# A transformer block on 8 cores: the first mixes, ten blank products and the k weights in two loads

## The chip, the cores and the metric

The kernel runs on all 8 cores of one Trainium2 chip. Each core works alone on its share of the batch, with the same program and the same weights; no core sends anything to another. A core has TensorE (PE in the profile, with its weight loads as PEld), VectorE (DVE), ScalarE (ACT), GpSimd (POOL) and SyncE (SP, which here only issues transfers), each with its own stream of instructions, and 16 DMA engines between them. Streams wait for one another through semaphores. The metric is the device time of the slowest core in microseconds; before the change it is 149.99 us, the median of 3 runs (149.65 to 150.09).

## The reference

The input x is 32 sequences of 512 tokens with 256 channels in fp32, so each core has four sequences ("batches" below). The block is a macaron: half a feed-forward step, attention, half a feed-forward step again, each behind a layer normalisation and added to the stream.

```
x = x + 0.5 * ffn(layernorm(x), W_r, W_k, W_v, mu_r, mu_k)
x = x + attn(layernorm(x), Wq, Wk, Wv, Wo, bo)
x = x + 0.5 * ffn(layernorm(x), W_r, W_k, W_v, mu_r, mu_k)

ffn(z):  z_prev = z shifted down by one token (first row zero)
         xr = mu_r*z + (1-mu_r)*z_prev ;  xk = mu_k*z + (1-mu_k)*z_prev
         out = sigmoid(xr @ W_r.T) * (square(relu(xk @ W_k.T)) @ W_v.T)
attn(z): 16 heads of 16 channels; the energies of two heads a, b are summed over all tokens,
         softmax over b, and the values of the heads are mixed by it; then @ Wo + bo
```

What matters here is the very beginning: the layer normalisation of a batch (mean and variance of each token, its reciprocal root, the normalised tokens), their transposition to channels by tokens, the mix of each token with the one before it, and the first product with W_k.

## The kernel before, in words

**Tiles.** A batch is four tiles of 128 tokens by 256 channels (T = 4), loaded in two halves of two tiles. After transposition it is two chunks of 128 channels by 512 tokens (N = 2). Weights lie as 128 partitions by two chunks by 256.

**Precision.** Products run on pairs: a value is split into a high part (rounded by ScalarE or VectorE, `mix_high`, `split_high`) and a low part (the difference, `mix_low`, `split_low`), and each product is high by high, high by low and low by high. TensorE's `k_high(q, c)` are four products of 512 columns for chunk c of pass q, `k_low(q)` the four with the mix's low part. There are eight passes (four batches, first and second feed-forward), numbered q = 0 to 7.

**Order.** Nothing plans the work at run time. Each engine's stream is a list written by hand (lines 303 to 320 for SP, 526 to 549 for TensorE, 675 to 703 for ScalarE, 876 to 909 for VectorE, 932 to 942 for GpSimd) and is run in that order; an instruction that waits holds up all that stand behind it on its engine. PSUM is four buffers handed from use to use by the table at line 208.

**The beginning, step by step.**
- SP issues the first half of x's first batch (line 303); ScalarE issues its second half, the identity and mu (lines 675 to 677). SP then waits until the first half has landed (line 304) before it issues the k weights, x's second batch in two halves, the other feed-forward weights, and so on.
- TensorE starts with 21 blank products (`warm`, line 524: a zero tile times itself into a buffer that nobody reads). A call of `warm` gives two instructions, as fp32 products do.
- VectorE reads the statistics of the first batch (`first_stats`), makes mean and variance (`moments`), GpSimd the reciprocal root and the shift (`root`, lines 918 to 930), and VectorE and ScalarE normalise the tiles. TensorE transposes them (`turn_f`, through line 328) and does 8 blank products more.
- ScalarE copies the transposed chunks scaled by mu (`scale`, line 596), VectorE adds the shifted part (`mix_prev`, line 771), ScalarE rounds that (`mix_high`, line 605), VectorE makes its low part (`mix_low`, line 250), and TensorE runs `k_high(0, 0)`, `k_high(0, 1)` and `k_low(0)`.
- In VectorE's list (lines 877 to 879) the statistics of both halves of the second batch, `stats("1", 1, 0)` and `stats("1", 1, 1)`, stand ahead of the two `mix_prev(0, "k", c)`; each waits for the load of its half (line 715). `moments("1", 1)` follows the mixes. From these moments GpSimd makes the second batch's root and shift, and ScalarE normalises its first two tiles (`normalize_f(1, 0)`, line 567), which stand in its list ahead of the rounding of the r mixes, the rectifier `relu(0)`, the squares and the second batch's scaled copies.
- `split_high("fk")` on ScalarE waits for the k weights (line 558) and makes their high part; GpSimd makes the low part (line 275).

Of the kernel before, what the change touches and what calls it, by code (L numbers as in the profile page):

```python
# [60 lines left out]
def macaron(nc, x, f_wk, f_wr, f_wv, wk, wo, wq, wv, mu_in, bo_in, masks, out):  # L61
    B, S, C = x.shape
    T = S // P
    N = C // P
# [16 lines left out]
    with ExitStack() as ctx:  # L81
# [4 lines left out]
        def signal(name, per=1):  # L86
            return Signal(ctx.enter_context(nc.semaphore(name)), per)
# [11 lines left out]
        raw, WH, WL = {}, {}, {}  # L99
# [56 lines left out]


        ident_in, constants_in, mu_in_done = signal("ident_in", 16), signal("constants_in", 16), signal("mu_in_done", 16)
        weight_in = {w: signal(f"weight_in_{w}", 16) for w in ("fk", "fr", "fv", "k", "o", "q", "v")}
        bo_in_done = signal("bo_in_done", 16)  # L160
        x_in = [signal(f"x_in{b}", 16) for b in range(2 * B)]
        x_stored = signal("x_stored", 16)
# [135 lines left out]
        @block.sync  # L298
        def _(sp):
            def load_weight(w, src, dst):  # L300
                sp.dma_start(dst[:, :, :], src).then_inc(weight_in[w].sem, 16)

            load_x(sp, 0, 0)
            sp.wait_ge(*x_in[0].at(0))
            load_weight("fk", f_wk, raw["fk"])
            load_x(sp, 1, 0); load_x(sp, 1, 1)
            load_weight("fr", f_wr, raw["fr"]); load_weight("fv", f_wv, raw["fv"])
            load_x(sp, 2, 0); load_x(sp, 2, 1)
            load_weight("k", wk, raw["k"])
            sp.dma_start(constants[:, P:2 * P + H], masks[:, P:2 * P + H]).then_inc(constants_in.sem, 16)  # L310
            load_x(sp, 3, 0); load_x(sp, 3, 1)
            load_weight("q", wq, wq_d); load_weight("v", wv, wv_d); load_weight("o", wo, raw["o"])
            sp.dma_start(bo_all[:, :], bo_in).then_inc(bo_in_done.sem, 16)

            for b in range(B):
                q = pass_of("2", b)
                for h, part in enumerate(PARTS[q]):
                    sp.wait_ge(*shared_at(added, ADD_BY, 2 * q + h))
                    sp.dma_start(out_t[b][:, part, :], res[b][:, part, :]).then_inc(x_stored.sem, 16)
            sp.wait_ge(x_stored.sem, 16 * sum(len(PARTS[pass_of("2", b)]) for b in range(B)))  # L320

        @block.tensor
        def _(pe):
# [49 lines left out]
            def turn_f(q, c):  # L373
                ps, freed = PSUM["turn_f", q]
                if freed:
                    pe.wait_ge(*freed)
                turn(ps, z_f[q % 2], lambda h, k: first_at(2 * h + k) if q == 0 else shared_at(zf_made, NORM_BY, 2 * q - 2 + h, k), c).then_inc(zt_done.sem, 1)
# [148 lines left out]
            pe.wait_ge(blank_set.sem, 1)  # L526
            warm(21)
            pe.wait_ge(ident_in.sem, 16)
            turn_f(0, 0); turn_f(0, 1); warm(8); k_high(0, 0); k_high(0, 1); k_low(0); turn_f(1, 0); turn_f(1, 1)
            r_high(0, 0); r_high(0, 1); r_low(0); v_high(0, 0); v_high(0, 1); v_low(0, 0); v_low(0, 1); k_high(1, 0)  # L530
            k_high(1, 1); k_low(1); turn_f(2, 0); turn_f(2, 1); r_high(1, 0); r_high(1, 1); r_low(1); v_high(1, 0)
            gram(0); v_high(1, 1); v_low(1, 0); turn_corner(0); v_low(1, 1); turn_a(0); gram_wk(0); k_high(2, 0)
# [19 lines left out]
        def _(act):  # L552
# [2 lines left out]

            def split_high(w):

                act.wait_ge(*weight_in[w].at(0))
                act.activation(WH[w][:, :, :], raw[w][:, :, :], ACT.Copy).then_inc(w_high_made[w].sem, 1)

            def normalize_first():
# [144 lines left out]
        def _(dve):  # L706
# [168 lines left out]

            dve.memset(minus_half[:, :], -0.5).then_inc(halves_set.sem, 1)
            first_stats(0); first_stats(1); first_stats(2); moments("1", 0); normalize_first(); one_less_mu()
            stats("1", 1, 0); stats("1", 1, 1); mix_prev(0, "k", 0); mix_prev(0, "k", 1); moments("1", 1)
            mix_low(dve, 0, "k"); mix_prev(0, "r", 0); mix_prev(0, "r", 1); normalize_f(1, 1); stats("1", 2, 0)
            stats("1", 2, 1); stats("1", 3, 0); moments("1", 2); split_low(dve, "fv"); mix_prev(1, "k", 0)  # L880
            mix_prev(1, "k", 1); act_low(dve, 0); mix_low(dve, 1, "k"); apply_gate(0, 0); apply_gate(0, 1)
# [103 lines left out]
```

## Time and profile before

The rows come from one execution under the profiler, with the times of its eight cores.

| what | value |
|---|---|
| time of the three timed runs | 150.09, 149.99, 149.65 us |
| time of the profiled execution | 150.21 us |
| span of its slowest core, core 4 | 148.6 us |
| spans of cores 0 to 7 | 146.7, 145.5, 145.5, 146.9, 148.6, 145.7, 146.9, 145.6 us |
| mean granted clock of TensorE, core 4 | 0.986 |
| busy on core 4: PE, DVE, ACT, POOL | 139.7, 122.3, 97.0, 81.5 us |
| chain that ended last, core 4 | PE 84%, DMA 7%, ACT 3%, DVE 2%, issue 2% |
| loads of x issued by SP | 7 of 256 KB, 7.5 us to landing in the median |
| load of the k weights | 1 of 256 KB, 4.6 us to landing |

A timeline row gives start and length in us, engine, line, operation, what it writes and reads, the count, and in brackets the idle time of the engine just ahead with what ended it. A span runs from the first to the last instruction of a core; the time of an execution is longer than the span by what lies around it.

### The profile page before, as it was taken

What the parts mean: (1) busy time and instruction counts of PE and PEld (TensorE: products, weight loads), DVE (VectorE), ACT (ScalarE), POOL (GpSimd) and SP (SyncE); (2) the same over time, 40 slices, a digit from 0 to 9 for tenths busy, and PEclk for the clock granted to TensorE, in tenths of its full rate; (3) what the DMA queues carried; (4) which work ended last, traced back from release to release, by engine and by line L of the source; (5) the groups of instructions that cost most, each with busy time, mean ns of one, the idle gap of its engine ahead of it and who ended that gap; (6) DMA issues with size and microseconds to landing.
All of it is one profiled execution on the core that took longest, in us unless ns stands there. A gap on an engine that the chain in (4) does not pass through costs nothing.

```text
span 148.6 us, 3691 instructions; the slowest of 8 cores (145.5 to 148.6 us)
## 1 busy us (share of the span) xinstructions
PE 139.7 (94%) x1022; PEld 131.6 (89%) x1022; DVE 122.3 (82%) x288; ACT 97.0 (65%) x165; POOL 81.5 (55%) x89
## 2 busy tenths in 40 slices
PE   6954998999999999999999999999999999999991
PEld 6943898899989999998999998999999999889990
DVE  0556988989997999779998979599697999999943
ACT  2144989999778997108696356549860969589620
POOL 1051792639895420981319957550499379905293
PEclk9999599999999999999999999999999999999999
DMA  2699930000000000000000000000000000231025
GB/s 77 143 220 297 277 125 2 0 0 4 2 0 0 7 0 0 0 4 2 0 0 7 0 0 4 0 0 0 4 2 2 0 4 2 82 130 47 28 83 199
DMA packets 5986, 6.52 MB, mean 44 GB/s; under 512 B 592, under 2 KB 5072, under 8 KB 5968
## 3 DMA queue, kind: packets, MB, share of 16 engines
q1 hardware_dynamic: 5408, 5.97, 13.5%
q10 hardware_dynamic: 560, 0.33, 0.7%
q8 instruction: 9, 0.15, 0.4%
q14 instruction: 9, 0.07, 0.1%
HBM read 4.20 MB, written 2.10 MB: 42 GB/s over the span
## 4 chain that ended last, share of the span: by engine, by line
PE 84%; DMA 7%; ACT 3%; DVE 2%; issue 2%; SPq 1%; DVEq 0%; ACTq 0%
PE ps_a L351 12%; PE ps_d L365 10%; PE ps_c L351 9%; PE ps_c L359 8%; PE ps_d L435 7%; DMA res<-in_x 7%; PE ps_a L359 6%; PE ps_c L501 5%; PE ps_b L336 5%; PE ps_c L336 5%; PE ps_b L328 4%; PE ps_b L342 2%; PE ps_c L342 2%; PE ps_a L328 2%; PE ps_b L351 1%
## 5 line engine op out<-in xcount | busy, mean ns | idle before, releaser
L259 POOL TENSOR_TENSOR act_l<-act_k,act_h 128x512 fp32r<-128x512 f32 x8 | 10.2, 1297 | 15.4 <-ACT act_k L623 15.4
L293 POOL TENSOR_TENSOR res<-res,gate 128x512 f32<-128x512 f32 (+1 forms) x12 | 14.5, 1221 | 7.5 <-DVE gate L792 7.4
L567 ACT ACTIVATE z_f<-res,shift,rstd 128x256 f32<-128x256 f32 x21 | 11.2, 599 | 5.8 <-POOL shift L930 5.8
L721 DVE BATCH_NORM_STATS2 stats<-res 128x6 f32<-128x256 f32 x28 | 10.1, 413 | 2.3 <-DMA res<-in_x 1.8
L435 PE MATMUL ps_d<-z_a 128*128 128x256 f32 (+1 forms) x64 | 11.2, 328 | 0.0
L435 PEld LDWEIGHTS ps_d<-z_a 128*128 128x128 f32 x64 | 10.0, 191 | 1.0 <-issue 0.2
L250 POOL TENSOR_TENSOR mix1k_l<-mix1k,mix1k_h 128x512 fp32r<-128x512 f32 x4 | 5.5, 1378 | 8.1 <-ACT mix1k_h L605 8.1
L328 PE MATMUL ps_b<-constants,z_f 128*128 128x128 f32 x56 | 8.4, 278 | 1.5 <-DVE z_f L747 1.5
L524 PE MATMUL ps_d<-blank 128*128 128x128 f32 x58 | 8.4, 313 | 1.4 <-POOL blank L932 1.4
L524 PEld LDWEIGHTS ps_d<-blank 128*128 128x128 f32 x58 | 8.2, 228 | 1.4 <-issue 1.4
L926 POOL TENSOR_TENSOR rstd<-var,minus_half 128x4 f32<-128x4 f32 x8 | 9.2, 1144 | 0.2
L328 PEld LDWEIGHTS ps_b<-constants,z_f 128*128 128x128 f32 x56 | 6.7, 142 | 2.5 <-issue 2.2
L924 POOL TENSOR_SCALAR neg_mean<-mean_var 128x4 f32<-128x4 f32 x8 | 1.8, 229 | 12.3 <-DVE mean_var L737 6.2
L620 ACT ACTIVATE act_h<-act_k 128x1024 fp32r<-128x1024 f32 x8 | 8.5, 1058 | 0.1
L623 ACT ACTIVATE act_k<-act_k 128x1024 f32<-128x1024 f32 x8 | 8.5, 1056 | 0.0
L250 POOL TENSOR_TENSOR mix1r_l<-mix1r,mix1r_h 128x512 fp32r<-128x512 f32 x4 | 5.1, 1292 | 5.4 <-DVE mix1r L771 5.4
L351 PE MATMUL ps_a<-w_fv_h,act_h 128*128 128x256 f32 x32 | 8.1, 285 | 0.0
L501 PE MATMUL ps_c<-mixed_v_h,zt_h 128*128 128x256 f32 x32 | 8.0, 290 | 0.0
L250 POOL TENSOR_TENSOR mix0k_l<-mix0k,mix0k_h 128x512 fp32r<-128x512 f32 x6 | 7.7, 1295 | 0.6 <-ACT mix0k_h L605 0.6
L351 PE MATMUL ps_a<-w_fv_l,act_h 128*128 128x256 f32 x32 | 8.0, 282 | 0.0
L250 POOL TENSOR_TENSOR mix0r_l<-mix0r,mix0r_h 128x512 fp32r<-128x512 f32 x6 | 7.9, 1331 | 0.2 <-ACT mix0r_h L605 0.2
L501 PE MATMUL ps_c<-mixed_v_h,zt_l 128*128 128x256 f32 x32 | 7.8, 281 | 0.0
(222 smaller groups left out, 519.1 us busy)
## 6 DMA issues: line engine op xcount, KB each, us to landing
res<-in_x SPq DMA_DIRECT2D x7, 256.0 KB, 7.5
out<-res SPq DMA_DIRECT2D x6, 256.0 KB, 2.2
out<-res SPq DMA_DIRECT2D x4, 128.0 KB, 1.7
res<-in_x ACTq DMA_DIRECT2D x1, 256.0 KB, 4.1
w_fk<-in_f_wk SPq DMA_DIRECT2D x1, 256.0 KB, 4.6
w_fr<-in_f_wr SPq DMA_DIRECT2D x1, 256.0 KB, 6.9
w_fv<-in_f_wv SPq DMA_DIRECT2D x1, 256.0 KB, 7.1
w_k<-in_wk SPq DMA_DIRECT2D x1, 256.0 KB, 7.2
```

Source lines behind the costliest of these rows:

```text
L250: done = eng.tensor_tensor(mix_l[s][j][:, part, :], mix[s][j][:, part, :], mix_h[s][j][:, part, :].bitcast(F32), ALU.subtract)
L259: done = eng.tensor_tensor(act_l[s][:, part, :], act_k[s][:, part, :], act_h[s][:, part, :].bitcast(F32), ALU.subtract)
L293: eng.tensor_tensor(stream, stream, gate[q % 2][:, part, :], ALU.add).then_inc(added[ADD_BY[2 * q + h]].sem, 1)
L328: done = pe.transpose(ps[:, c * S + t * P:c * S + (t + 1) * P], z[:, t, c * P:(c + 1) * P], ident)
L336: pe.matmul(chan(ps)[:, d, :], wp[:, c, d * P:(d + 1) * P], src_h[:, c, :], start=(c == 0 and k == 0), stop=False, skip_group_check=True)
L351: pe.matmul(tok(ps)[:, t, :], src_h[:, c, t * P:(t + 1) * P], wp[:, c, :], start=(t % 2 == 0 and c == 0 and k == 0), stop=False, skip_grou ...
L359: done = pe.matmul(tok(ps)[:, t, :], src_l[:, c, t * P:(t + 1) * P], w_h[:, c, :], start=False, stop=(c == N - 1), skip_group_check=True)
L365: done = pe.matmul(out, lhs, rhs, start=(start and i == 0), stop=(stop and i == len(terms) - 1), skip_group_check=True)
L435: done = pe.matmul(out, za[:, columns.start:columns.start + P], za[:, columns], start=(t == 0 and columns.start == 0), stop=(t == T - 1), ...
L501: pe.matmul(tok(ps)[:, t, :], z[:, c, t * P:(t + 1) * P], mixed_v_h[:, c, :], start=(t % 2 == 0 and c == 0 and k == 0), stop=False, skip_g ...
L524: pe.matmul(ps_d[:, 0:P], blank[:, :], blank[:, :], start=True, stop=True)
L567: act.activation(z[:, t, :], res[b][:, t, :], ACT.Identity, scale=rstd[n, b][:, t:t + 1], bias=shift[n, b][:, t:t + 1]).then_inc(made.sem, 1)
```

## The change

Three edits. SP loads the k weights of the feed-forward in two transfers, one for each chunk, with a semaphore each; the first is issued right behind the first half of x, ahead of SP's wait for it, the second behind that wait. ScalarE's split of these weights waits for both. TensorE runs ten blank products for eight ahead of the first k product. And on VectorE the two first mixes move from behind the second batch's statistics to between those of its first and its second half.

```
-        weight_in = {w: signal(f"weight_in_{w}", 16) for w in ("fk", "fr", "fv", "k", "o", "q", "v")}
+        weight_in = {w: signal(f"weight_in_{w}", 16) for w in ("fr", "fv", "k", "o", "q", "v")}
+        fk_in = [signal(f"fk_in{c}", 16) for c in range(N)]
...
             load_x(sp, 0, 0)
-            sp.wait_ge(*x_in[0].at(0))
-            load_weight("fk", f_wk, raw["fk"])
+            for c in range(N):
+                if c == 1:
+                    sp.wait_ge(*x_in[0].at(0))
+                sp.dma_start(raw["fk"][:, c, :], f_wk[:, c, :]).then_inc(fk_in[c].sem, 16)
             load_x(sp, 1, 0); load_x(sp, 1, 1)
...
-            turn_f(0, 0); turn_f(0, 1); warm(8); k_high(0, 0); k_high(0, 1); k_low(0); turn_f(1, 0); turn_f(1, 1)
+            turn_f(0, 0); turn_f(0, 1); warm(10); k_high(0, 0); k_high(0, 1); k_low(0); turn_f(1, 0); turn_f(1, 1)
...
-                act.wait_ge(*weight_in[w].at(0))
+                for done in fk_in if w == "fk" else [weight_in[w]]:
+                    act.wait_ge(*done.at(0))
...
-            stats("1", 1, 0); stats("1", 1, 1); mix_prev(0, "k", 0); mix_prev(0, "k", 1); moments("1", 1)
+            stats("1", 1, 0); mix_prev(0, "k", 0); mix_prev(0, "k", 1); stats("1", 1, 1); moments("1", 1)
```

## Rows read from the trace of the kernel before

**Rows 1.** Cores 1, 3 and 4: span from first to last instruction, mean granted clock.
```profile
core 1: 145.5 us, clock 0.998
...
core 3: 146.9 us, clock 1.000
core 4: 148.6 us, clock 0.986
```

**Rows 2.** Chain of waits of core 4: start, length, what.
```profile
5.66 6.73 DMA res<-in_x
```

**Rows 3.** Timeline of VectorE on core 4: statistics of both batches, first mixes.
```profile
4.82 0.76 DVE L727 BATCH_NORM_STATS2 stats<-res 128x6 f32<-128x256 f32 x2 [3.63 <-DMA res<-in_x]
...
10.23 0.75 DVE L721 BATCH_NORM_STATS2 stats<-res 128x6 f32<-128x256 f32 x2 [0.35 <-DMA res<-in_x]
12.48 0.75 DVE L721 BATCH_NORM_STATS2 stats<-res 128x6 f32<-128x256 f32 x2 [1.49 <-DMA res<-in_x]
13.15 1.39 DVE L771 SCALAR_TENSOR_TENSOR mix0k<-ps_b,one_minus_mu,mix0k 128x511 f32<-128x511 f32 x2
```

**Rows 4.** Timelines of TensorE, first k products: core 4 (passes 0, 1), core 1 (pass 1).
```profile
14.86 0.77 PE L336 MATMUL ps_c<-mix0k_h,w_fk_h 128*128 128x512 f32 x1 [2.19 <-ACT mix0k_h L605]
...
26.61 0.40 PE L336 MATMUL ps_a<-mix1k_h,w_fk_h 128*128 128x512 f32 x1
...
23.54 0.39 PE L336 MATMUL ps_a<-mix1k_h,w_fk_h 128*128 128x512 f32 x1
```

**Rows 5.** Windows of core 4: busy by engine, granted clock, DMA share, GB/s.
```profile
14.90:18.30 3.40, 3.40 (x8) 2.75 (x9) 3.11 (x5) 3.40 (x7) 2.69 (x4) 0.51 0.99 269
```

**Rows 6.** Timelines of VectorE: core 1, and last the first statistics of core 3.
```profile
4.20 0.75 DVE L727 BATCH_NORM_STATS2 stats<-res 128x6 f32<-128x256 f32 x2 [3.01 <-DMA res<-in_x]
...
9.44 1.41 DVE L721 BATCH_NORM_STATS2 stats<-res 128x6 f32<-128x256 f32 x4 [0.17 <-DVE one_minus_mu L709]
10.76 1.39 DVE L771 SCALAR_TENSOR_TENSOR mix0k<-ps_b,one_minus_mu,mix0k 128x511 f32<-128x511 f32 x2
...
12.98 1.22 DVE L250 TENSOR_TENSOR mix0k_l<-mix0k,mix0k_h 128x1024 fp32r<-128x1024 f32 x1 [0.26 <-ACT mix0k_h L605]
...
21.14 1.23 DVE L259 TENSOR_TENSOR act_l<-act_k,act_h 128x1024 fp32r<-128x1024 f32 x1
...
5.43 0.75 DVE L727 BATCH_NORM_STATS2 stats<-res 128x6 f32<-128x256 f32 x2 [4.24 <-DMA res<-in_x]
```

**Rows 7.** Timelines of core 1: ScalarE's scaled copies and normalising, GpSimd's shift.
```profile
9.91 1.27 ACT L596 ACTIVATE mix0k<-ps_b,mu 128x512 f32<-128x512 f32 x2 [0.29 <-PE ps_b L328]
...
14.44 1.08 ACT L567 ACTIVATE z_f<-res,shift,rstd 128x256 f32<-128x256 f32 x2
...
14.10 0.20 POOL L930 TENSOR_TENSOR shift<-neg_mean,rstd 128x4 f32<-128x4 f32 x1 [0.20 <-POOL rstd L926]
```

**Rows 8.** Window of core 1: PE, PEld, DVE, ACT, POOL busy, clock, DMA, GB/s.
```profile
14.50:21.00 6.50, 6.13 (x41) 4.99 (x41) 6.38 (x18) 6.50 (x12) 5.73 (x6) 1.00 0.60 195
```

**Rows 9.** Timeline of TensorE on core 1: blanks, k products, product with act_l.
```profile
10.11 1.95 PE L524 MATMUL ps_d<-blank 128*128 128x128 f32 x16
12.47 0.47 PE L336 MATMUL ps_c<-mix0k_h,w_fk_h 128*128 128x512 f32 x1 [0.42 <-ACT mix0k_h L605]
...
14.40 1.10 PE L342 MATMUL ps_c<-mix0k_l,w_fk_h 128*128 128x512 f32 x4
...
22.52 1.18 PE L359 MATMUL ps_c<-w_fv_h,act_l 128*128 128x256 f32 x8
```

**Rows 10.** Timeline of SP on core 4: issue of the k weights.
```profile
4.79 0.34 SPq L301 DMA_DIRECT2D w_fk<-in_f_wk  x1
```

**Rows 11.** Windows of core 4, as in rows 5; the last column is GB/s.
```profile
4.25:4.50 0.25, 0.25 (x3) 0.25 (x2) 0.00 (x0) 0.00 (x0) 0.00 (x0) 1.00 0.97 297
...
5.00:5.25 0.25, 0.25 (x5) 0.25 (x4) 0.25 (x2) 0.00 (x0) 0.00 (x0) 1.00 0.04 8
...
11.25:12.25 1.00, 1.00 (x11) 1.00 (x10) 0.00 (x0) 0.55 (x1) 0.40 (x1) 1.00 0.81 251
```

## The prediction

> **What bounds the kernel now.** I read the list of cores first, because a run lasts as long as its slowest core. Three cores stand for the eight [rows 1]: core 1 at 145.5 us for four that lie within 0.2 of it, core 3 at 146.9 for three within 0.2, and core 4 alone at 148.6. The profiled execution took 150.21 us, so 1.61 us lie around the span of core 4.
>
> The chain of waits of core 4 comes next [rows 2]: in the first 13 us its longest piece is the load of x's second batch, issued at 5.66 and landed 6.73 us later, at 12.39. The VectorE timeline shows who waits for it [rows 3]: the statistics of that batch's second half stand idle 1.49 us and start at 12.48, and the first mixes, queued behind them, start only at 13.15. TensorE pays next [rows 4]: its first k product idles 2.19 us, and the granted clock is then 0.51, the lower of the two levels, for 3.40 us [rows 5].
>
> How much of that reaches the end? I take two marks: T0, the start of the first statistics (x has landed), and K1, the start of the second batch's first k product. Core 1: T0 4.20 [rows 6], K1 23.54 [rows 4], end 145.5. Core 4: T0 4.82, K1 26.61, end 148.6. From K1 to the end it is 122.0 us on both [rows 1, 4], so whatever K1 loses or gains, the span does. From T0 to K1 core 1, where no load makes VectorE wait, needs 19.34 us. Core 3 with T0 5.43 [rows 6] should then end at 5.43 + 19.34 + 122.0 = 146.8, and reads 146.9. Core 4 needs 21.79. Of its extra 2.45, the mixes' late start makes (13.15 - 4.82) - (10.76 - 4.20) = 1.77, and (26.61 - 13.15) - (23.54 - 10.76) = 0.68 comes behind it with the lower clock [rows 3, 4, 6].
>
> **The order on VectorE, where the load is late.** The two mixes no longer stand behind the second half's statistics. They need ScalarE's scaled copies; on core 1 these are two in 1.27 us from 9.91 [rows 7], the first done near 10.55. With 0.07 for the hand-over the first mix starts at 10.62, which is T0 + 6.42. On core 4 that is 11.24 in place of 13.15, and the first half's statistics, at 10.23 for 0.75 us, are done before. Two mixes take 1.30 of VectorE (1.39 in the row, less the 0.09 by which neighbours overlap: 9.44 + 1.41 is 10.85, the next starts at 10.76 [rows 6]), so the second half is wanted at 12.54. It landed by 12.39: 0.15 of slack, and the stall of 1.49 goes. TensorE's 2.19 go with it, and so the 0.68.
>
> **The same order, where nothing was late.** Here the edit costs. On core 1 two statistics more stand behind the mixes instead of before them: 1.41 for four less 0.75 for two is 0.66 [rows 3, 6]. The mixes start 0.14 earlier (10.62 for 10.76), so the second batch's moments come 0.52 later. What is late next is traced by engine:
> - VectorE: its low part of the k mix started at 12.98 after a wait of 0.26 for ScalarE [rows 6]. That wait is covered now; without it the start is 10.62 + (2.22 - 0.26) + 0.66 = 13.24, 0.26 later.
> - GpSimd makes the shift from the moments: 14.10 becomes 14.62, done at 14.82 [rows 7]. ScalarE's normalising of the second batch, at 14.44 before, waits for it: some 14.92, 0.48 later. Queued behind it on ScalarE are the r mixes' copies, the rectifier, the squares and the next batch's scaling, and ScalarE is busy 6.50 of the 6.50 us after 14.50 [rows 8]: it has no idle time to make the 0.48 good. The last of these before K1 is the square that VectorE's low part of the activations takes (21.14, done at 22.37 [rows 6]).
> - TensorE's product with that low part stood at 22.52 [rows 9], 0.15 behind it. It becomes 23.00, and K1 moves by 0.48: T0 + 19.82.
> Below, this is bounded by the 0.26 of VectorE alone (if ScalarE finds slack); nothing excludes 0.1 more. I take 0.48, the chain that the rows spell out.
>
> **Ten blank products for eight.** Eight calls are 16 instructions in 1.95 us, 0.122 each [rows 9]; two calls more are four instructions, 0.49. On core 1 the blanks then end at 12.55, and the k products could start at 12.33 (12.47 less 0.14): 0.2 late. From 12.47 to 14.40 eight of them took 1.93, so they end near 14.5, and the products behind them wait for the low part until 13.24 + 1.22 = 14.46 and its hand-over anyway. Nothing in the sum; bare, it would be 0.2 at the most.
>
> **The k weights in two transfers.** SP gains one issue (the old one took 0.34 us [rows 10]), ahead of its wait, where it has nothing else to do; behind the wait as many issues stand as before. The first half, 131 KB, is queued behind x's first half on SP's queue and beside x's second half and the identity on ScalarE's. It can't make x earlier, so the bound below is nothing. Above: at core 4's 297 GB/s while x finishes, 131 KB are 0.44 us [rows 11], if all of it goes ahead of x on a core or on its neighbour. Nearest is the row behind it, where the engines of core 4 move 8 GB/s between 5.00 and 5.25: there is room right after x, so I take 0.10. As to x's second batch, 131 KB less stand before it; at 251 GB/s that is up to 0.52 us of earlier landing. It is not in the sum: the second half's 0.15 of slack suffices without it.
> The Trainium skill speaks against this edit (DMA: Bandwidth & Descriptors, "Queues, rings and completion order"): each DMA engine takes turns between the queues that have work for it, packet by packet, so the new half takes turns from what ScalarE issued. By that rule x's second half would be later by up to the 0.44 above, and the sum 149.1; the trace shows the engines empty right behind x, which bears out a small part of it at most.
>
> **The sum.** Unstalled, every core needs T0 + 19.82 + 122.0, with 0.10 on T0. Core 4: 4.82 + 0.10 + 19.82 + 122.0 = 146.7. Core 3 now ends last: 5.43 + 0.10 + 19.82 + 122.0 = 147.35, with 1.61 around it 148.96. That is 1.25 less than the 150.21 of the profiled execution. The timed runs lie at 149.99 in the median, 149.65 to 150.09; their slowest cores then span about 148.0 to 148.5, as far out as core 4 and not as cores 1 and 3. So the same 1.25 comes off: 148.7 us.
>
> **The rivals.**
> - *The batch's first half takes the second's place.* VectorE still reads the first half's statistics ahead of the mixes, and on core 4 they waited 0.35 [rows 3]. If it lands as late as the second half does now (12.39), the mixes start at 13.15 again, K1 is 13.15 + 19.82 - 6.42 = 26.55, and the run takes 150.2 in the profile's terms, 149.9 against the median: no change. For it: loads on this core are slow. Against: it has 0.3 us to spare, was 2 us ahead, and has fewer bytes before it.
> - *TensorE's clock falls elsewhere.* The early k products leave small idle times ahead of the low parts, about 0.2 each by the sums above. If they cost the clock, core 4's 0.68 comes back on core 3: 149.4. Against: only the idle time of 2.19 was followed by the lower level there; core 1 kept 1.00 in its window with idle times in it [rows 8].
> - *Slower: x itself is what is late.* If on the slowest core of the timed runs the first batch lands late, there is no stall of the second to remove; then the reorder costs its 0.48 and the early weights up to 0.44 of x: 149.99 + 0.92 = 150.9. It decides from T0 = 148.4 - 122.0 - 19.34 = 7.1 on. Against: the latest T0 that I read is 5.43, 1.6 less.
>
> **How the numbers follow.** The forecast gets 0.71, the first half's wait 0.13, the clock 0.07, late x 0.09. Within the forecast, the early weights move it by -0.10 to +0.34, the moments by -0.22 to +0.1, and core 3's late x may be this execution's: were T0 4.82 at the worst, 0.6 would go. That is 148.0 to 149.3. For 8 in 10 the range reaches towards the case of no change: 147.9 to 149.9. A measurement can tell about 0.3%, 0.45 us, from no change. Faster by more: nearly all of the forecast's 0.71 and most of the clock's, 0.74. Within it: the first half's 0.13 and what is left of those, 0.17. Slower: 0.09.
>
> **What would show it.** In the changed kernel's VectorE timeline the mixes start at about T0 + 6.4 on every core, with no wait of over 0.2 for x's second batch behind them. TensorE's first k product has no idle time ahead of it and the clock reads 1.00 there. ScalarE's normalising of the second batch follows the shift and is late by some 0.5 on cores that never stalled, which end about 0.5 later than now. K1 to the end is still 122.0. The spread of the cores shrinks from 3.1 us to about the spread of T0. Wrong it would be if a load still stops VectorE ahead of the mixes, if T0 moves by over 0.4, or if the unstalled cores lose over 0.8.

## The result, and the profile after

The changed kernel takes 151.76 us (median of four runs, 151.39 to 152.15). The kernel before, in the same rounds, took 149.82 (149.64 to 150.09). The ratio is 1.0146, with a 95% interval of 1.0103 to 1.0189: the change makes the kernel slower, where 148.7 with a range of 147.9 to 149.9 was forecast. Below, "late" and "early" core mean the later and the earlier of two neighbours (0 and 1, 2 and 3, 4 and 5, 6 and 7); line numbers have moved by one to four. Slow executions, with a die at a lower clock or over 1.5% above the fastest of their kernel, are left out of all times; of e11 below that leaves one.

The profiled execution took 151.66 us, and its slowest core is core 3. The list of cores of the changed kernel answers to [rows 1]:

```profile
core 1: 150.0 us, clock 0.986
core 2: 148.6 us, clock 0.989
core 3: 150.1 us, clock 1.000
core 4: 149.6 us, clock 0.987
core 5: 147.8 us, clock 0.997
```

The fastest core is now 147.8; before, four cores ended below 146. And core 3 is the slowest with the clock at 1.000, so a clock is not what sets this span. (Cores 1 and 4 read 0.50, the lower level, in the window 13.00 to 15.00, behind their late x; their K1, 21.15 and 21.16 behind T0, is not later for it.) On the page of the changed kernel, the part on the chain that ended last says where to look (share of the span by engine):

```profile
PE 81%; DVE 5%; ACT 4%; DMA 4%; POOL 2%; issue 2%; DVEq 0%; ACTq 0%; POOLq 0%
```

DMA fell from 7% to 4%: the second batch's load left the chain. VectorE grew, and GpSimd came in. The chain of waits of core 3 (start, length, what; [rows 2] before) names both new pieces:

```profile
1.06 5.60 DMA res<-in_x
...
16.26 2.05 POOL rstd L930
```

The first is the load of the first batch, landed at 6.66. The second is GpSimd's reciprocal root of the second batch. VectorE's timeline of core 3 (start, length; in brackets the idle time ahead) answers to [rows 3, 6]:

```profile
6.75 0.75 DVE L731 BATCH_NORM_STATS2 stats<-res 128x6 f32<-128x256 f32 x2 [5.56 <-DMA res<-in_x]
...
13.28 1.41 DVE L775 SCALAR_TENSOR_TENSOR mix0k<-ps_b,one_minus_mu,mix0k 128x511 f32<-128x511 f32 x2 [0.53 <-ACT mix0k L600]
14.61 0.74 DVE L725 BATCH_NORM_STATS2 stats<-res 128x6 f32<-128x256 f32 x2
15.46 0.38 DVE L741 BATCH_NORM_AGGREGATE mean_var<-stats 128x2 f32<-128x6 f32 x4
15.94 0.17 DVE L743 TENSOR_SCALAR var<-mean_var 128x4 f32<-128x4 f32 x1
16.18 1.23 DVE L251 TENSOR_TENSOR mix0k_l<-mix0k,mix0k_h 128x1024 fp32r<-128x1024 f32 x1
```

T0 is 6.75 (5.43 on this core before). The mixes start at T0 + 6.53, and no statistics wait for the second batch any more, on any core: the stall is gone. But the variance comes at T0 + 9.19, and the low part of the mix starts just behind it. GpSimd's timeline of core 3 shows the root beside that low part, and the shift behind the root:

```profile
16.26 2.04 POOL L930 TENSOR_TENSOR rstd<-var,minus_half 128x4 f32<-128x4 f32 x1
18.50 0.20 POOL L934 TENSOR_TENSOR shift<-neg_mean,rstd 128x4 f32<-128x4 f32 x1 [0.20 <-POOL rstd L930]
```

The same instruction in the kernel before, GpSimd's timeline of core 1:

```profile
12.86 1.04 POOL L926 TENSOR_TENSOR rstd<-var,minus_half 128x4 f32<-128x4 f32 x1
```

There the root starts 0.12 ahead of the low part (12.98 in [rows 6]) and takes 1.04. Here it starts 0.08 behind it (16.26 and 16.18) and takes 2.04. It does so on all eight cores. ScalarE (core 3) waits for the shift before it normalises the second batch ([rows 7] before):

```profile
18.80 1.09 ACT L571 ACTIVATE z_f<-res,shift,rstd 128x256 f32<-128x256 f32 x2 [1.71 <-POOL shift L934]
```

That is T0 + 12.05, against 14.44 - 4.20 = 10.24 before. TensorE's timeline of core 3 shows what it does to the end ([rows 4, 9] before):

```profile
12.70 2.40 PE L527 MATMUL ps_d<-blank 128*128 128x128 f32 x20
15.02 0.48 PE L339 MATMUL ps_c<-mix0k_h,w_fk_h 128*128 128x512 f32 x1
...
17.55 1.16 PE L345 MATMUL ps_c<-mix0k_l,w_fk_h 128*128 128x512 f32 x4 [0.45 <-DVE mix0k_l L251]
19.54 0.30 PE L331 MATMUL ps_b<-constants,z_f 128*128 128x128 f32 x1 [0.83 <-ACT z_f L571]
...
27.90 0.40 PE L339 MATMUL ps_a<-mix1k_h,w_fk_h 128*128 128x512 f32 x1
```

No idle time stands ahead of the first k product. But TensorE idles 0.83 for the second batch's normalised tokens, and K1 is T0 + 21.15, against 19.34 on an unstalled core before. From K1 to the end it is 150.1 - 27.90 = 122.2, hardly more than the 122.0 before.

So the whole difference in span stands ahead of K1. Core 4 before: 4.82 + 21.79 + 122.0 = 148.6. Core 3 after: 6.75 + 21.15 + 122.2 = 150.1. T0 costs 1.93, the path from T0 to K1 gives back 0.64 (the 2.45 that core 4 lost by the stall, less 1.81 that the new order costs), and the rest differs by 0.2. On every late core T0 is 6.23 to 6.75, on every early one 4.21 to 4.64; before it was 4.15 to 5.43 on all eight.

### The profile page after: what moved, and what is told of

The parts are those of the page before. It is cut to its first block, busy times and chain, and to the rows that moved or that the text cites. A ratio compares the mean times of both kernels' runs of the same rounds, so it can differ in the third digit from the quotient of the medians.

```text
span 150.1 us, 3701 instructions; the slowest of 8 cores (147.8 to 150.1 us)
## 1 busy us (share of the span) xinstructions
PE 141.4 (94%) x1026; PEld 132.3 (88%) x1026; DVE 123.3 (82%) x288; ACT 96.9 (65%) x165; POOL 82.4 (55%) x89
## 2 busy tenths in 40 slices
DMA packets 6130, 6.52 MB, mean 43 GB/s; under 512 B 608, under 2 KB 5344, under 8 KB 6112
## 4 chain that ended last, share of the span: by engine, by line
PE 81%; DVE 5%; ACT 4%; DMA 4%; POOL 2%; issue 2%; DVEq 0%; ACTq 0%; POOLq 0%
PE ps_a L354 12%; PE ps_d L368 10%; PE ps_c L354 9%; PE ps_c L362 8%; PE ps_d L438 7%; PE ps_a L362 6%; PE ps_c L504 5%; PE ps_b L339 5%; PE ps_b L331 4%; DMA res<-in_x 4%; PE ps_c L339 2%; PE ps_b L345 2%; POOL rstd L930 2%; PE ps_a L331 2%; PE ps_b L354 1%
## 5 line engine op out<-in xcount | busy, mean ns | idle before, releaser
L331 PE MATMUL ps_b<-constants,z_f 128*128 128x128 f32 x56 | 9.2, 282 | 3.1 <-DVE z_f L751 2.0
L527 PE MATMUL ps_d<-blank 128*128 128x128 f32 x62 | 10.2, 342 | 1.4 <-POOL blank L936 1.4
L527 PEld LDWEIGHTS ps_d<-blank 128*128 128x128 f32 x62 | 10.0, 257 | 1.4 <-issue 1.4
L930 POOL TENSOR_TENSOR rstd<-var,minus_half 128x4 f32<-128x4 f32 x8 | 9.9, 1237 | 0.2
L751 DVE TENSOR_SCALAR z_f<-res,mean_var,rstd 128x256 f32<-128x256 f32 x11 | 6.0, 591 | 2.7 <-POOL rstd L930 2.7
```

What stands on the lines that cost most here:

```text
L331: done = pe.transpose(ps[:, c * S + t * P:c * S + (t + 1) * P], z[:, t, c * P:(c + 1) * P], ident)
L527: pe.matmul(ps_d[:, 0:P], blank[:, :], blank[:, :], start=True, stop=True)
L930: pool.tensor_tensor(rstd[n, b][:, :], var[n, b][:, :], minus_half[:, :], ALU.pow).then_inc(rstd_made[n].sem, 1)
```

## The experiments

Theories. *Order*: VectorE's new order costs each core 1.81 between T0 and K1, by the later moments and by a root that falls behind the low part; on cores where the clock falls behind TensorE's longer idle times, that costs about 1.0 more. *Early*: the k weights' first half, issued at 1.55 us, makes x late on one core of each pair. Rivals: the split itself, the ten blanks, the bytes, SyncE's queue. Times are medians; ratios are against the kernel before on the same chip, whose medians were 149.28 to 149.82. "Late pairs" counts the pairs with a core whose T0 is 6 us or more in the profiled execution.

| run | what it changes | us | ratio, 95% | late pairs | K1 - T0, nothing waiting |
|---|---|---|---|---|---|
| before | | 149.82 | 1 | 0 | 19.34 |
| after | order, split and early, 10 blanks | 151.76 | 1.0146 (1.0103-1.0189) | 4 | 21.15 |
| e1 | order alone | 151.34 | 1.0162 (1.0107-1.0218) | 1 | 21.14 |
| e2 | split and early alone | 150.81 | 1.0117 (1.0055-1.0179) | 4 | 19.34 |
| e3 | after, both halves behind the wait | 151.37 | 1.0159 (1.0105-1.0213) | 0 | 21.14 |
| e4 | order, first r mix ahead of the low part | 150.22 | 1.0042 (0.9998-1.0087) | 1 | 20.47 |
| e5 | early half on ScalarE's queue, at 2.59 | 149.35 | 0.9997 (0.9968-1.0025) | 1 | 19.35 |
| e6 | order, blanks against the idle times | 150.18 | 1.0056 (1.0026-1.0085) | 0 | 21.15 |
| e7 | whole k load early, at 1.55 | 150.32 | one run | 4 | 19.34 |
| e8 | identity and mu behind x | 149.62 | 1.0000 (0.9961-1.0039) | 0 | 19.35 |
| e9 | whole k load on ScalarE's queue, at 2.58 | 149.41 | 0.9995 (0.9961-1.0028) | 0 | 19.34 |
| e10 | mu (2 KB) on SyncE at 1.55 | 149.88 | one run | 2 | 19.34 |
| e11 | early half on SyncE at 3.96 | 150.45 | one run left | 1 | 19.34 |
| e12 | early half on ScalarE's queue at 1.58 | 151.03 | one run | 4 | 19.34 |
| e13 | early half on SyncE at 2.25 | 150.08 | one run | 2 | 19.34 |
| e14 | e5, e4's order and blanks together | 149.76 | 1.0005 (0.9977-1.0033) | 1 | 20.47 |

**One part each (e1 to e3).** e1 takes the kernel before and changes VectorE's list alone:

```
-            stats("1", 1, 0); stats("1", 1, 1); mix_prev(0, "k", 0); mix_prev(0, "k", 1); moments("1", 1)
+            stats("1", 1, 0); mix_prev(0, "k", 0); mix_prev(0, "k", 1); stats("1", 1, 1); moments("1", 1)
```

> The kernel before with the new order on VectorE alone (one load of the k weights, 8 blanks). Theory: T0 (start of the first statistics) is as before, 4.2 on the early core of a pair and 4.8 to 5.4 on the late one, and the reciprocal root of the second batch on GpSimd takes about 2.0 us on every core, because VectorE's low part of the k mix now starts just ahead of it; K1 (first k product of the second batch) is T0 + 21.15 as in the changed kernel, so the slowest core has 5.4 + 21.15 + 122.1 = 148.7 and the run 150.3, while the cores that never waited for x end near 147.5. Rival (the prediction's sum): the root keeps 1.04, K1 is T0 + 19.82, the run 148.9. Rival (the loads slow GpSimd, not the order): the root keeps 1.04 here.

Measured: 151.34. The root takes 2.04 on all eight cores, T0 is 4.24 to 5.05 but for one core at 6.27. K1 is T0 + 21.14 on five cores and 21.8 to 22.1 on three. So the order alone makes the kernel 1.6% slower, and on three cores something costs 0.6 to 1.0 more. The one late x, with the loads as before, shows that a core above 6 us occurs without the early half too. e2 is the change without that line and with eight blanks (the lines are against the changed kernel):

```
-            stats("1", 1, 0); mix_prev(0, "k", 0); mix_prev(0, "k", 1); stats("1", 1, 1); moments("1", 1)
+            stats("1", 1, 0); stats("1", 1, 1); mix_prev(0, "k", 0); mix_prev(0, "k", 1); moments("1", 1)
```

> The kernel before with the k weights in two loads, the first issued ahead of SP's wait, alone (old order, 8 blanks). Theory: T0 is 6.2 to 6.8 on the late core of each pair (4.8 to 5.4 before) and 4.2 to 4.5 on the early one; the root keeps 1.04; K1 is T0 + 19.34 where x's second batch is in time, so at least 6.75 + 19.34 + 122.0 + 1.6 = 149.7, and up to 152 if its second half stalls VectorE by 2 us as on core 4 before. Rival (the late T0 of the changed kernel was that execution's, not the edit's): T0 at most 5.5 and the run 149.5 to 150.

Measured: 150.81. All four pairs have a late core, at 6.04, 6.33, 6.91 and 7.46; the root is 1.04 again. On the late cores VectorE also waits for the second batch, and K1 is T0 + 19.75 to 20.41. The early half alone is 1.2% slower. e3 keeps everything of the change but the early issue (again against the changed kernel):

```
-                if c == 1:
+                if c == 0:
                     sp.wait_ge(*x_in[0].at(0))
```

> The changed kernel with both halves of the k weights issued behind SP's wait (new order, 10 blanks). If the early issue is what delays x, T0 is back at 4.2 and 4.8 to 5.4, and the run is within 0.3 us of the order alone (150.3 by theory): neither the split nor the two blank products cost anything. If the split itself (a transfer and 128 packets more) delays x's second batch, VectorE waits for it behind the mixes and the run is over 150.8. If the blanks cost, the first k product starts at the end of the blanks and K1 is T0 + 21.4 or more.

Measured: 151.37, no late pair, the root 2.04; three cores wait 0.84 to 1.28 for the second batch's first half. It equals e1, so the split and the two blank calls cost nothing that shows. The two faults don't add up (1.6% and 1.2%, but 1.5% together), because the time is the slowest core's. In the profiled executions that is a core with a late x in e1 and e2 and one with the lower clock and a late second batch in e3; and on e2's late cores there is a wait for the second batch, 0.4 to 1.1 by K1, that the order takes away.

**The root and the low part (e4).** The order again, with one r mix between moments and low part:

```
-            mix_low(dve, 0, "k"); mix_prev(0, "r", 0); mix_prev(0, "r", 1);
+            mix_prev(0, "r", 0); mix_low(dve, 0, "k"); mix_prev(0, "r", 1);
```

> The order alone, and in it VectorE's first r mix put ahead of the low part of the k mix. Theory (the root cannot read its operands while VectorE runs a subtraction of two tiles in SBUF that started first): the root starts beside the r mix, which reads PSUM, and takes 1.04; the shift is 1.0 earlier than in the order alone, K1 about T0 + 20.1, the slowest core 5.4 + 20.1 + 122.1 = 147.6, the run 149.2. Rival (the root is slow for its place in time, or for the loads): it keeps about 2.0, the run stays at 150.3 or above.

Measured: 150.22. GpSimd's timeline of core 0 of e4:

```profile
14.39 1.04 POOL L926 TENSOR_TENSOR rstd<-var,minus_half 128x4 f32<-128x4 f32 x1
15.64 0.53 POOL L930 TENSOR_TENSOR shift<-neg_mean,rstd 128x4 f32<-128x4 f32 x1 [0.20 <-POOL rstd L926]
```

and VectorE's timeline of that core, the low part:

```profile
14.90 1.21 DVE L250 TENSOR_TENSOR mix0k_l<-mix0k,mix0k_h 128x1024 fp32r<-128x1024 f32 x1
```

The root, 0.51 ahead of the low part, takes 1.04 again. Now the shift, which starts inside the low part, takes 0.53 instead of 0.20 and ends 0.06 behind it. K1 is T0 + 20.47, 0.67 earlier than in e1. The kernel before had a case of its own, at the third batch. VectorE's and GpSimd's timelines of core 1 before:

```profile
18.91 0.69 DVE L275 TENSOR_TENSOR w_fv_l<-w_fv,w_fv_h 128x512 fp32r<-128x512 f32 x1
...
19.12 1.37 POOL L926 TENSOR_TENSOR rstd<-var,minus_half 128x4 f32<-128x4 f32 x1
```

This root starts inside another subtraction and ends 0.89 behind its end (20.49 for 19.60), just as the root in the changed kernel ends 0.89 behind the low part. So the neighbour is what lengthens GpSimd's work, and it does so to whichever instruction starts inside such a subtraction. The order still costs 1.13; the normalise shows 1.12 of it, 0.83 by the later moments and 0.33 by the longer shift, less 0.04 between shift and normalise.

**The clock (e6).** e1, with blank products in the two idle times that the changed kernel's TensorE row shows (0.45 and 0.83):

```
-            turn_f(0, 0); turn_f(0, 1); warm(8); k_high(0, 0); k_high(0, 1); k_low(0); turn_f(1, 0); turn_f(1, 1)
+            turn_f(0, 0); turn_f(0, 1); warm(8); k_high(0, 0); k_high(0, 1); warm(2); k_low(0); warm(4); turn_f(1, 0); turn_f(1, 1)
```

> The order alone with blank products in TensorE's two idle times: two calls ahead of the product with the low part of the k mix (idle 0.45) and four ahead of the second batch's transposes (idle 0.83). Theory: on the cores that show a mean clock of 0.989 the lower level falls on the r products behind these idle times and makes K1 T0 + 22.1 in place of 21.15; with the blanks the clock is 1.00 on all cores, K1 is T0 + 21.15 to 21.3 on all, and the run is 0.6 to 1.0 shorter than the order alone (151.34), some 150.5. Rival (those cores are late for another reason, and the clock is low by itself): cores with 22.1 remain, the run stays at 151.3.

Measured: 150.18, K1 at T0 + 21.15 on all cores but one (21.57, where VectorE waits 0.31 for the first batch's second half). Windows of core 0 (length, then busy and count of PE, PEld, DVE, ACT, POOL, granted clock, DMA share, GB/s), first e1:

```profile
15.00:19.60 4.60, 3.34 (x15) 2.17 (x16) 4.60 (x10) 3.14 (x6) 3.76 (x5) 1.00 0.77 238
19.60:23.20 3.60, 3.60 (x20) 3.60 (x19) 3.08 (x11) 3.60 (x6) 3.03 (x4) 0.53 0.04 15
```

and e6 in the same windows:

```profile
15.00:19.60 4.60, 4.37 (x26) 3.32 (x25) 4.60 (x10) 3.15 (x6) 3.77 (x5) 1.00 0.73 234
19.60:23.20 3.60, 3.60 (x32) 3.60 (x32) 3.10 (x11) 3.60 (x6) 3.05 (x4) 1.00 0.00 0
```

In e1 TensorE is busy 3.34 of 4.60 us, and in the stretch behind it the granted clock is 0.53, the lower level, though TensorE is busy throughout. With the idle times filled it is 1.00, and K1 on this core comes at T0 + 21.15 for 22.12: 0.97 for the clock. The idle times alone do not decide it: seven cores of e1 have both, and only three of them (0, 1 and 7) read 0.53 to 0.61 in the second window; the others read 1.00. The same lower clock stands on cores 0, 2 and 6 of the changed kernel (K1 at T0 + 22.1, 22.1 and 21.7), but these have an early x and end at 148.4 to 148.6.

**The early transfer (e5, e7, e12).** e5 keeps the old order and issues the early half from ScalarE, behind mu:

```
             for dst, src, done in ((ident, masks[:, 0:P], ident_in), (mu[:, :, :], mu_in, mu_in_done)):
                 act.dma_start(dst, src).then_inc(done.sem, 16)
+            act.dma_start(raw["fk"][:, 0, :], f_wk[:, 0, :]).then_inc(fk_in[0].sem, 16)
```

> As the early half alone, but the early half of the k weights is issued by ScalarE behind mu, so that on SP's queue nothing stands behind the first half of x until it has landed. If the place in SP's queue is what delays x, T0 is back at 4.2 and 4.8 to 5.4 and the run at 149.8. If it is the bytes that the two cores of a pair fetch in the first microseconds, the late core of a pair still has T0 of 6.0 to 7.5 and the run is 150.5 to 151.

Measured: 149.35, T0 4.17 to 5.13 but for one core at 6.07. The cost is gone, and no gain has come; VectorE still waits for the second batch on six cores, up to 1.23. e7 issues the whole k load early on SyncE, twice the bytes:

```
-            sp.wait_ge(*x_in[0].at(0))
             load_weight("fk", f_wk, raw["fk"])
+            sp.wait_ge(*x_in[0].at(0))
```

> The kernel before with the whole load of the k weights (256 KB, one transfer) ahead of SP's wait. If the delay of x grows with the bytes that go beside it, the late core of a pair has T0 of 7.5 to 9 (half the bytes gave 6.0 to 7.5). If it is the presence of a further transfer, T0 is 6.0 to 7.5 as with the half.

Measured: 150.32 in one run, all four pairs late, at 6.97, 6.54, 7.01 and 6.57. The mean of these, 6.77, is hardly more than with half the bytes (6.53 in the changed kernel, 6.69 in e2): bytes are not the price. e12 is e5 with the half right behind x's second half, ahead of identity and mu:

```
             load_x(act, 0, 1)
+            act.dma_start(raw["fk"][:, 0, :], f_wk[:, 0, :]).then_inc(fk_in[0].sem, 16)
```

> The early half on ScalarE's queue, but issued at about 1.6, right behind x's second half and ahead of the identity and mu; SP's queue as in the run with the half behind mu. If the moment of issue (the bytes then compete with the whole of x) is the cause, T0 is 6 to 7.5 on the late core of each pair. If SP's queue is, T0 is 4.2 to 5.4 with a rare core at 6.

Measured: 151.03 in one run. ScalarE's timeline of core 5 of e12 has the issue:

```profile
1.57 0.49 ACTq L678 DMA_DIRECT2D w_fk<-in_f_wk  x1
```

and VectorE's timeline of the same core the first statistics:

```profile
7.63 0.75 DVE L730 BATCH_NORM_STATS2 stats<-res 128x6 f32<-128x256 f32 x2 [6.44 <-DMA res<-in_x]
```

Late cores in all four pairs, 6.41 to 7.63, with nothing early on SyncE. So SyncE's queue is not the cause. Against e5 the same bytes went on the same queue 1.0 us sooner: the moment of issue was left.

**The moment (e11, e13, e10).** e11 ties SyncE's early issue to a blank call of TensorE. The expectation speaks of the fourth; it was behind the fifth, and the issue then stood at 3.96 (lines against e2):

```
-                if c == 1:
-                    sp.wait_ge(*x_in[0].at(0))
+                sp.wait_ge(*(warmed if c == 0 else x_in[0]).at(0))
```

> The early half alone, issued by SP as there, but 1.1 us later: SP first waits for the fourth of the 21 blank calls, so the issue stands at about 2.6 as it did on ScalarE's queue. If SP's queue is the cause, T0 is still 6 to 7.5 on the late core of each pair. If the moment of issue is, T0 is 4.2 to 5.4 with a rare core at 6.

Measured: 150.45, one pair late (6.15), the others 4.4 to 5.53. At 3.96 the half comes so late that this told little. e13 is the same behind the first blank call (lines against the kernel before):

```
-            warm(21)
+            pe.matmul(ps_d[:, 0:P], blank[:, :], blank[:, :], start=True, stop=True).then_inc(warmed.sem, 1)
+            warm(20)
```

> The kernel before, with the k weights' first half issued by SyncE without the wait for x, behind the first blank call only, so that its issue should stand near 2.0 to 2.6 us, later than the 1.5 of the changed kernel and earlier than the 3.96 of the later one. Order of VectorE's work as before. If it is the moment of issue that delays x on the late core of a pair: T0 at 6 us or more in fewer than four pairs, the rest 4.2 to 5.4. If any early transfer on SyncE's queue does it: late cores at 6.0 to 7.5 in all four pairs. K1 stays at T0+19.34 where the clock is full either way; the span then is 147.7 to 148.2 with T0 at 5, 149.5 to 150.5 with T0 at 7.

Measured: 150.08 in one run, issue at 2.25. Two pairs have a late core, and only just, at 6.09 and 6.07; the other late ones are 5.62 and 5.31. SyncE's timeline of core 1 of e13 has the two issues, the first of them at 2.26:

```profile
2.26 4.11 SPq L307 DMA_DIRECT2D w_fk<-in_f_wk  x2
```

and VectorE's timeline of that core the first statistics:

```profile
6.09 0.75 DVE L731 BATCH_NORM_STATS2 stats<-res 128x6 f32<-128x256 f32 x2 [4.89 <-DMA res<-in_x]
```

On one queue with the same bytes, 0.7 us of delay in the issue goes with late cores at 5.3 to 6.1 in this one execution, for 6.0 to 7.5 in the changed kernel and e2. e10 puts something tiny at 1.55, the 2 KB of mu, with the old order:

```
+            sp.dma_start(mu[:, :, :], mu_in).then_inc(mu_in_done.sem, 16)
             sp.wait_ge(*x_in[0].at(0))
...
-            for dst, src, done in ((ident, masks[:, 0:P], ident_in), (mu[:, :, :], mu_in, mu_in_done)):
+            for dst, src, done in ((ident, masks[:, 0:P], ident_in),):
```

> The kernel before with mu (2 KB) issued by SP right behind the first half of x, ahead of its wait, and no longer by ScalarE. If the presence of a second transfer on SP's queue is what delays x on the late core of a pair, T0 is 6 to 7 there as with the half (131 KB) and the whole (262 KB) of the k weights. If it is bytes in flight at that moment, T0 is 4.2 to 5.4.

Measured: 149.88 in one run, two pairs late at 6.30 and 6.32. That 2 KB did this is not shown, nor that e13's two late pairs are the early half's. Where the loads are as before, e1 and e4 have one late pair each. The spans say the same: a core of 148.0 us or more, which a late x or a stall gives, stands in two pairs of e10 and of e13. Of 64 executions of the kernel before, timed beside the experiments, 9 have two or three such pairs, and none has four. With the half or the whole issued near 1.55, all four pairs have one every time (four executions of e2, one each of e7 and e12).

**Looking for a gain (e8, e9, e14).** e8 issues identity and mu only after x's first half has landed, to make x earlier (ScalarE's first activation also moves ahead of that wait; its lines are not shown):

```
+            act.wait_ge(*x_in[0].at(0))
             for dst, src, done in ((ident, masks[:, 0:P], ident_in), (mu[:, :, :], mu_in, mu_in_done)):
                 act.dma_start(dst, src).then_inc(done.sem, 16)
```

> The opposite of the early half: the kernel before with the identity (64 KB) and mu issued by ScalarE only when the first half of x has landed. If bytes beside x are what delays it on the late core of a pair, its T0 falls from 4.8 to 5.4 to some 4.4 to 5.0, rare cores at 6 and above disappear, and the run is 148.4 to 149.3, faster than before. If only a transfer in SP's queue matters, T0 stays. The identity is wanted at T0 + 4.5; if it comes later than that, the transposes wait for it and K1 - T0 is over 19.34 on every core.

Measured: 149.62. Early and late cores stand about as before (T0 4.22 to 4.43 and 4.79 to 5.08, for 4.15 to 4.32 and 4.81 to 5.43), and the time stays; x is not earlier for having less beside it. e9 moves the whole k load to ScalarE's queue behind mu:

```
             sp.wait_ge(*x_in[0].at(0))
-            load_weight("fk", f_wk, raw["fk"])
...
                 act.dma_start(dst, src).then_inc(done.sem, 16)
+            act.dma_start(raw["fk"][:, :, :], f_wk).then_inc(weight_in["fk"].sem, 16)
```

> An attempt at a faster kernel from what the runs showed: the kernel before with the whole load of the k weights (256 KB, one transfer) issued by ScalarE behind mu, so that on SP's queue x's second batch is the first thing behind the wait; order and blanks as before. If a load on ScalarE's queue that late leaves T0 as it was (the early half there did: 4.2 to 5.1, one core at 6.1), x's second batch lands some 0.8 us earlier, VectorE's waits for it go, K1 is T0 + 19.34 to 19.5 on every core and the run is 148.6 to 149.3, faster than before by 0.3 to 0.7 us in the median. If 256 KB beside x delay it on that queue too, T0 on the late core is 5.5 to 7 and the run 149.5 to 150.5.

Measured: 149.41. VectorE waits for the second batch on no core (core 2 waits 0.50 for the first batch's second half), but T0 reaches 5.68 on core 5, which ends last at 147.5. In this execution the stall goes, and x takes its place. e14 mends all three faults at once: e5's queue, e4's order, ten blanks ahead of the k products and blanks in both idle times (the second ones ahead of both turns of the second batch, where the expectation says the second turn). Its edits beside e5's, against the kernel before:

```
-            turn_f(0, 0); turn_f(0, 1); warm(8); k_high(0, 0); k_high(0, 1); k_low(0); turn_f(1, 0); turn_f(1, 1)
+            turn_f(0, 0); turn_f(0, 1); warm(10); k_high(0, 0); k_high(0, 1); warm(3); k_low(0); warm(2); turn_f(1, 0); turn_f(1, 1)
...
-            stats("1", 1, 0); stats("1", 1, 1); mix_prev(0, "k", 0); mix_prev(0, "k", 1); moments("1", 1)
-            mix_low(dve, 0, "k"); mix_prev(0, "r", 0); mix_prev(0, "r", 1);
+            stats("1", 1, 0); mix_prev(0, "k", 0); mix_prev(0, "k", 1); stats("1", 1, 1); moments("1", 1)
+            mix_prev(0, "r", 0); mix_low(dve, 0, "k"); mix_prev(0, "r", 1);
```

> The change with three repairs: the early half of the k weights on ScalarE's queue behind mu, the first r mix ahead of the k mix's low part, and blanks ahead of the k products' low part and of the second batch's second turn. T0 4.2 to 5.1 with at most one core at 6, root 1.04, first k product of the second batch at T0+20.5 (the normalise stays at T0+11.4, 1.1 later than before), clock 1.00 on the r products. If the order of VectorE costs what is left by the later normalise, the slowest core ends near 149.1 to 149.5: same as before within the interval, ratio 0.995 to 1.003, not faster by 0.3%. If the mixes between the statistics free VectorE for a gain that the other faults only hid, the ratio is below 0.993.

Measured: 149.76, K1 at T0 + 20.47 (20.6 at most), clock 1.00 in the window 19.60 to 23.20 on every core, no core stalled ahead of its mixes, one core with T0 at 6.23. The same time as before: what the order gives where a load is late it takes from every core. No version beat the kernel before.

## Why the prediction was wrong, by its own steps

- **The stall goes: right.** Mixes at T0 + 6.52 or 6.53 on all cores (forecast 6.42), no wait for the second batch behind them, no idle time ahead of the first k product. The first half's wait, the rival at no change, did not come true in the changed kernel; in e3, without the early issue, it did (1.28).
- **The moments: mis-sized.** Forecast 0.52 later, measured 0.84 to 0.85 (variance at T0 + 9.19 for 12.54 - 4.20 = 8.34). The mixes start only 0.03 earlier for 0.14 (the 0.07 of hand-over stood in no row, and the start came 0.11 behind that sum), and from first mix to variance it is 15.94 - 13.28 = 2.66 for 1.78, 0.88 more for the 0.66 of the sum: a pair of statistics by itself costs 0.74 and a gap of 0.11 before its moments, which the difference of two rows did not hold.
- **The shift and the normalise: the step that failed.** The prediction moved the root at its old length, so that the normalise was 0.48 late. It is 1.81 late: 0.85 from the moments and 1.00 from the root at 2.04 for 1.04, less 0.04 between shift and normalise. The rows had a warning: the root started 0.12 ahead of the low part, and I shifted one by 0.52 and the other by 0.26 without asking what happens when they change places. The sum had the root at T0 + 9.2 and the low part at T0 + 9.04: the new order of the two stood in it already. The price stood in the same trace, too, in the third batch's root at 1.37. The Trainium skill (SBUF — State Buffer, "SBUF: two separate sides") has the rule: a VectorE operation with two inputs in SBUF and a GpSimd operation that reads SBUF share a pair of ports under an exclusive lock, and whoever starts first holds it for the whole instruction. For GpSimd behind VectorE the trace agrees: the low part ends at 17.41, the root at 18.30, 0.89 later for work that takes 1.04 alone. The other way round it does not: in the kernel before the root began first, and the low part still took 1.22.
- **ScalarE has no slack: right to the hundredth.** From normalise to K1 it is 27.90 - 18.80 = 9.10, and 23.54 - 14.44 = 9.10 before [rows 4, 7]. So K1 moves by the full 1.81 where 0.48 was forecast.
- **T0: the second step that failed.** Taken 0.10, bound 0.44; on core 3 T0 is 1.32 later (6.75 for 5.43), and the three other late cores stand 1.4 to 1.8 later than the later T0 of their pair in the profile before. The bound let 131 KB pass at core 4's 297 GB/s [rows 11], and took the empty engines behind x for room. Windows of core 3, as in [rows 11], before:

```profile
2.50:5.00 2.50, 2.50 (x14) 2.50 (x14) 0.00 (x0) 1.49 (x2) 0.00 (x0) 1.00 0.82 231
5.00:6.50 1.50, 1.50 (x9) 1.50 (x9) 0.96 (x5) 0.00 (x0) 0.00 (x0) 1.00 0.04 10
```

and after:

```profile
2.50:5.00 2.50, 2.50 (x14) 2.50 (x14) 0.00 (x0) 1.49 (x2) 0.00 (x0) 1.00 0.93 186
5.00:6.50 1.50, 1.50 (x9) 1.50 (x9) 0.00 (x0) 0.00 (x0) 0.00 (x0) 1.00 0.55 158
```

  Until 5.00 this core moves 186 GB/s for 231, though its engines are busier (0.93 for 0.82), and what is left flows at 158. By 6.50 it has moved 186 x 2.5 + 158 x 1.5 = 702 KB, against 592 before: nearly all of the half's 131 KB is in before x is complete. The half does not follow x: on this core it shares with it, and at a lower rate. The Trainium skill's rule that the prediction quoted (DMA: Bandwidth & Descriptors, "Queues, rings and completion order": queues take turns on an engine) agrees with that on the late cores; on the early ones of the same kernel x was not late at all, 4.21 to 4.64. The prediction had weighed the rule and set it down to a small part.
- **The clock, a rival at 0.07: came true on some cores.** It named idle time ahead of the low part, about 0.2; there are 0.45 there and 0.83 more ahead of the second batch's transposition, and the price is 0.97 for 0.68. It did not set the end of the profiled execution.
- **Ten blanks: right.** Nothing on the path (e3 against e1); on core 3 they end just where the k products start.
- **The slowest core.** Forecast for core 3: 147.35. Measured: 150.1, which is 2.75 more: 1.22 from T0, 1.33 from T0 to K1, 0.20 behind K1. The rival on the slower side named the order's and the early half's cost together, but wanted a T0 of 7.1 in the kernel before; a slower result needed only both terms at their true size. Two of the signs that the prediction set for being wrong came true, T0 moved by over 0.4 and the unstalled cores lost over 0.8. The bounds that it lists add up to 147.8 to 149.1, not to 148.0 to 149.3, and the result lies above either.

Not settled: why a transfer issued near 1.5 us delays x on one core of a pair alone, when half the bytes do as much as all. That the moment matters is shown by e12 against e5 (1.57 and 2.59 on one queue); 2.25 us and the 2 KB are open. The traces show one thing more: the two cores of a pair load at unequal rates in the kernel before already, and an early transfer is paid by the slower one. Windows of cores 2 (early) and 3 (late), before:

```profile
2.50:4.00 1.50, 1.50 (x9) 1.50 (x9) 0.00 (x0) 1.33 (x2) 0.00 (x0) 1.00 0.98 320
...
2.50:4.00 1.50, 1.50 (x9) 1.50 (x9) 0.00 (x0) 1.34 (x2) 0.00 (x0) 1.00 0.89 238
```

and after:

```profile
2.50:4.00 1.50, 1.50 (x9) 1.50 (x9) 0.00 (x0) 1.34 (x2) 0.00 (x0) 1.00 1.28 338
...
2.50:4.00 1.50, 1.50 (x9) 1.50 (x9) 0.00 (x0) 1.34 (x2) 0.00 (x0) 1.00 0.91 193
```

Over all pairs the early cores move 320 to 341 GB/s in this window before and 309 to 339 after, the late ones 238 to 263 and 193 to 228. In e7 and e12 the late ones move 188 to 229, in e5, with the half at 2.59, 238 to 264 again. What the two neighbours share, and why one of them is served better, no run here shows.

## What to carry to other kernels

Before moving an instruction by a few tenths, list which instruction of another engine it then overlaps: here 0.2 us decided which of two came first, and that doubled a small operation on the path. A reorder that helps only cores whose load is late is paid by all cores, and the slowest of eight takes whichever is worse. A free engine and a free queue at the start are not room for one more transfer: try it alone, and read the landing of the load that everything waits for on every core, not on the slowest.

## What the runs showed of the hardware that was not expected

- A GpSimd operation on 128 x 4 values takes 2.04 instead of 1.04 when it starts 0.08 behind a VectorE subtraction of 1.23, and 1.04 when it starts 0.12 ahead; the 0.20 shift takes 0.53 in the same place (e4). Behind subtractions of 1.23 and 0.69 alike the root ended 0.89 after the subtraction did.
- The lower clock came one stretch after the idle time that went ahead of it: 0.53 from 19.60 on in e1's core 0, where TensorE itself was busy 3.60 of 3.60. Of seven cores with the same idle times three fell to the lower level; with the idle times filled (e6) none did in this stretch.
- With an extra transfer of the k weights' half or whole issued near 1.55 us (by SyncE or ScalarE), exactly one core of each pair had its first statistics at 6.0 to 7.6 and the other at 4.2 to 5.0, in the profiled executions of four kernels of four.
